# First-layer scores by four row tiles, column-tiled projections, token-wise expert sums, a restack through outside memory, and a new order

## The edit

Four heads, rather than two, go through one `sa` or `sb` step of the first layer, each in a row tile of its own; they take four banks at once, and the eight banks are now one pool. The self scores' second pass has no mask products: GpSimd zeroes the exponentials instead (`causal`). The projection `p0` is cut from one tile of 96 columns and one of 32 into four of 32. The expert sums have tokens on the rows, with bias rows added by GpSimd (`xb`), so `mo` and `bk` are gone. The restack writes six transfers to memory outside the core (`out0`) and reads four back (`back0`). Waits that another wait already covers are left out, and the scheduler has new durations, a charge for changing the tiling, and a preference for staying in one.

```diff
 
-POOLS = {"bank": 6, "sums": 1, "moe": 1, "page": 29, "stage": 2, "slot0": 2, "slot1": 5, "probs": 3, "X": 6, "ctx": 6,
-         "V0": 2, "V1": 2, "negmax": 4, "rr": 2, "pair": 4, "norm": 16, "front": 1, "turn": 1, "A": 2, "B": 3}
-MOST = 10
-BRIEF = ("S", "mhl", "F", "G", "yT", "br", "X1")
-PERIOD = 20000
+POOLS = {"bank": 8, "sums": 1, "moe": 1, "page": 29, "stage": 2, "slot0": 2, "slot1": 5, "probs": 3, "X": 6, "ctx": 6,
+         "V0": 2, "V1": 2, "negmax": 4, "rr": 2, "pair": 4, "norm": 16, "front": 1, "hold": 2, "turn": 1, "A": 4, "B": 4}
+MOST = 8
+BRIEF = ("S", "mhl", "G", "yT", "br", "X1")
+PERIOD = 15000
 SWITCH = 40000
 SP_ISSUE = 600
 LANDING = 2600
+TURN = 97
+STICK = 2000
+CLAIM = True
 LATENCY = {"PE": 260, "ACT": 220, "DVE": 170, "POOL": 170, "SP": 0}
-STACK0 = 12
+WRITE = 3200
+READ = 4500
 STACK1 = 3
...
         self.end = None
+        rows = name in ("sa", "sb") and key[1] < 2
+        tall = name in ("pk", "pv") and key[1] == 1
+        self.mode = "rows" if rows else "columns" if name in ("va", "su", "p0") else "half" if tall or name == "w0" else ""
...
@@ -347,7 +360,12 @@
             best = None
             for e in LATENCY:
                 starts = []
+                claim = None
+                if e == "PE" and CLAIM and strict:
+                    claim = min((prio[s] for s, r in ready[e].items() if s.mode == "rows" and r <= at[e] and open_at(s, strict, True) is not None), default=None)
                 for s, r in ready[e].items():
+                    if claim is not None and prio[s] > claim and any(x == "bank" for x, _ in s.take):
+                        continue
                     free = open_at(s, strict) if s.take else 0.0
                     if free is not None:
                         starts.append((max(r, free, at[e]), s))
@@ -356,7 +374,8 @@
                 first = min(t for t, _ in starts)
                 if best is None or first < best[0]:
                     def rank(item):
-                        return prio[item[1]] + (SWITCH if item[1].table and item[1].table != table else 0)
+                        return prio[item[1]] + (SWITCH if item[1].table and item[1].table != table else 0) + (
+                            STICK if e == "PE" and item[1].mode != mode else 0)
                     best = (first, e, min((x for x in starts if x[0] <= first + 1), key=rank)[1])
             if not best and strict:
                 strict = False
...
             s.begin = now
             at[e] = now + s.ns + (1283 if s.table and s.table != table else 0)
+            if e == "PE":
+                begins = "" if s.name in ("w0",) or s.name == "sa" and s.key[1] == 0 else s.mode
+                at[e] += TURN * (begins != mode)
+                mode = s.mode
...
-            def stack0(b, a, i):
-                k = inst("slot0", b, a)
-                for c in range(NC):
-                    for s, v in still(sp, "lo0", b, c):
-                        sp.wait_ge(s, v)
-                if first(sp, "slot0"):
-                    sp.wait_ge(s_fill0, 1)
+            def out0(b, i):
+                for s, v in still(sp, "lo0", *latest("lo0", [(b, c) for c in range(NC)])):
+                    sp.wait_ge(s, v)
+                if first(sp, "pads"):
+                    sp.wait_ge(s_ones, 1)
+                    for tile in hold:
+                        for n in (0, 1):
+                            dst = tile[n, :, 3, :, :]
+                            src = slot0[1][0][0:64, :, :].rearrange("p c n -> p (c n)").bitcast(F32)
+                            sp.dma_start(dst, src).then_inc(s_pads, 16)
+                k = inst("hold", b)
                 if i == 0:
-                    vacated(sp, "slot0", b, a)
+                    vacated(sp, "hold", b)
                 hi, lo = stage_hi[inst("stage", b, "0")], stage_lo[inst("stage", b, "0")]
                 for term in range(3):
                     part = lo if term == 2 - i else hi
-                    for j in range(4):
-                        row = 32 * (2 * a + i) + D0 * j
-                        dst = slot0[i][k][32 * j + D0 * term:32 * j + D0 * term + D0, :, :]
-                        sp.dma_start(dst.bitcast(F32), part[row:row + D0, :, :].bitcast(F32)).then_inc(s_stack0[i][k], 16)
+                    src = part[64 * i:64 * i + 64, :, :].rearrange("p c n -> p (c n)").bitcast(F32)
+                    sp.dma_start(hold[k][i, :, term, :, :], src).then_inc(s_held[i][k], 16)
+
+            def back0(b, a, i):
+                k = inst("slot0", b, a)
+                for s, v in still(sp, "out0", b, i):
+                    sp.wait_ge(s, v)
+                if first(sp, "padded"):
+                    sp.wait_ge(s_pads, 32 * len(hold))
+                if i == 0:
+                    vacated(sp, "slot0", b, a)
+                src = hold[inst("hold", b)][i, NC * a:NC * a + NC].rearrange("j t d n -> (j t d) n")
+                sp.dma_start(slot0[i][k][:, :, :].rearrange("p c n -> p (c n)").bitcast(F32), src).then_inc(s_stack0[i][k], 16)
 
...
+            def causal(b, c):
+                for s, v in still(pool, "ex", *latest("ex", [(b, 0, 4 * c + j) for j in range(4)])):
+                    pool.wait_ge(s, v)
+                e = probs[inst("probs", b, 0, c)]
+                for at0 in (0, S):
+                    view = e[:, :, at0:at0 + P]
+                    ins = pool.affine_select(out=view, in_=view, compare_op=ALU.is_ge, fill=0.0, base=0,
+                                             pattern=[[0, 4], [1, P]], channel_multiplier=-1)
+                return ins
+
...
 
                 vacated(pe, "bank", *tag)
                 return bank(*tag)
+
+            def begin_four(name, b, a, heads):
+
+                def released(h):
+                    return max((PLAN.rank[use][1] for use in PLAN.prev["bank", (b, name, a, h)]), default=-1)
+                for h in sorted(heads, key=released, reverse=True):
+                    vacated(pe, "bank", b, name, a, h)
+                return [bank(b, name, a, h) for h in heads]
 
...
-                pe.matmul(dst[0:96, 0:S], col("wqkq", c * 96, 96), page(b, "xT", 0)[:, :], start=True, stop=True)
+                for x in range(3):
+                    pe.matmul(dst[32 * x:32 * x + 32, 0:S], col("wqkq", c * 96 + 32 * x, 32), page(b, "xT", 0)[:, :], start=True, stop=True,
+                              tile_position=(0, 32 * x), skip_group_check=True)
                 return pe.matmul(dst[96:P, 0:S], col("wk1", c * 32, 32)[0:CC], page(b, "cT", 0)[0:CC, :], start=True, stop=True,
...
-            def sa(b, a, p):
+            def sa(b, a, c):
                 if a > 1:
-                    return sa1(b, a, p)
-                for s, v in still(pe, "stack0", b, a, 0):
-                    pe.wait_ge(s, v)
-                for s, v in still(pe, "stack0", b, a, 1):
-                    pe.wait_ge(s, v)
+                    return sa1(b, a, c)
+                for i in (0, 1):
+                    for s, v in still(pe, "back0", b, a, i):
+                        pe.wait_ge(s, v)
                 if first(pe, "weights1"):
                     pe.wait_ge(s_w[1], 16)
+                heads = range(4 * c, 4 * c + 4)
+                four = begin_four("sa", b, a, heads)
+                if first(pe, "bias_product"):
                     for x in (0, 1):
-                        ins = pe.matmul(acc_sums[:, 0:C], col(f"bv{x}").to_broadcast([P, P]), col("wp"), start=x == 0, stop=x == 1)
+                        ins = pe.matmul(four[3][:, 0:C], col(f"bv{x}").to_broadcast([P, P]), col("wp"), start=x == 0, stop=x == 1)
                     ins.then_inc(s_product, 1)
-                    pe.wait_ge(s_fill0, 1)
-                pair = [begin(b, "sa", a, h) for h in (2 * p, 2 * p + 1)]
+                    pe.wait_ge(s_bias, 1)
                 if a == 0:
-                    mask_diagonal(pair, mask_qk)
+                    for dst in four:
+                        for t in range(T):
+                            pe.matmul(dst[:, 2 * t * P:2 * t * P + P], identb[:, :], mask_qk[:, :], start=t == 0, stop=False,
+                                      skip_group_check=True)
                 for t in range(T):
                     keys = P if a == 0 and t == 0 else S
                     to = (0, P)[t] if a == 0 else t * S
-                    for dst, h in zip(pair, (2 * p, 2 * p + 1)):
+                    for dst, h in zip(four, heads):
                         ins = pe.matmul(dst[:, to:to + keys], strip(0, b, a, h, 24)[:, t * P:(t + 1) * P],
                                         strip(1, b, a, h, 24)[:, 0:keys], start=a == 1, stop=True, tile_position=(32 * (h % 4), 0),
                                         skip_group_check=True)
                 return ins
-
...
-            def sb_(b, a, p):
+            def sb_(b, a, c):
                 if a > 1:
-                    return sb1(b, a, p)
-                for s, v in still(pe, "rows", b, a, p // 4):
-                    pe.wait_ge(s, v)
```

(79 more changed lines are left out.)

210 lines of the change are left out of this document (110 added, 100 removed).

## The computation

```python
x = x + xattn0(layernorm(x), ctx)   # 16 heads of width 8: causal self attention plus cross attention, one output projection
x = x + ffn0(layernorm(x))          # 15 experts, top 3, and one shared expert; relu
x = x + xattn1(layernorm(x), ctx)   # 16 heads of width 32: self attention, MLP, then cross attention, MLP
x = x + ffn1(layernorm(x))          # 64 small experts, top 8, and two shared ones; silu

def xattn0(x, c):
    q, k, v = heads(x @ Wq + bq), heads(x @ Wk + bk), heads(x @ Wv + bv)
    y = softmax(where(causal, q k^T / sqrt(8), -inf)) v
    qc, kc, vc = heads(x @ Wcq + bcq), heads(c @ Wck + bck), heads(c @ Wcv + bcv)
    y = y + softmax(qc kc^T / sqrt(8)) vc
    return y @ Wp + bp
```

## Where the time went without the edit

| | |
|---|---|
| time, median of 3 runs | 1287.8 us (1284.38 to 1289.4) |
| the profiled execution's own time | 1295.12 us |
| its span | 1293.4 us |
| mean granted clock of TensorE | 0.951 |
| TensorE (PE) busy, matmuls | 1165.7 us (90%), 9212 |
| TensorE weight loads (PEld) | 841.2 us (65%) |
| VectorE (DVE) busy | 714.5 us (55%) |
| ScalarE (ACT) busy | 719.6 us (56%) |
| GpSimd (POOL) busy | 278.4 us (22%) |
| share of TensorE in the chain that ended last | 75% |

### Profiler output for the unedited kernel

How to read it: one execution, slowest core, us unless ns; L and a number is a source line. 1 busy time by engine, 2 the same in 40 slices (tenths; PEclk the granted TensorE clock), 3 DMA queues, 4 the chain that set the end, 5 groups by cost and what they waited for, 6 DMA issues and landing times.

```text
span 1293.4 us, 25269 instructions
## 1 busy us (share of the span) xinstructions
PE 1165.7 (90%) x9212; PEld 841.2 (65%) x9212; DVE 714.5 (55%) x1957; ACT 719.6 (56%) x1467; POOL 278.4 (22%) x479
## 2 busy tenths in 40 slices
PE   3697979998989999899999998899999979889887
PEld 1444647667667656766676776667777767667666
DVE  2424727638638756764486636665575374264442
ACT  1143443654754665576657875476766547555553
POOL 1301211132132113212320132201333322121020
PEclk9996988989999999999999999899999989989798
DMA  5203134244035413626134143333352352233322
GB/s 188 36 5 79 35 79 95 50 87 121 12 69 137 100 23 88 167 58 174 39 75 120 47 109 76 85 93 96 75 140 59 88 145 63 76 101 94 91 78 62
DMA packets 45115, 110.45 MB, mean 85 GB/s; under 512 B 14784, under 2 KB 20032, under 8 KB 44736
## 3 DMA queue, kind: packets, MB, share of 16 engines
q1 hardware_dynamic: 33472, 71.07, 24.2%
q0 software_dynamic: 11520, 37.76, 10.0%
HBM read 43.76 MB, written 1.05 MB: 35 GB/s over the span
## 4 chain that ended last, share of the span: by engine, by line
PE 75%; DVE 6%; SPq 5%; DMA 5%; ACT 4%; issue 4%; POOL 1%; DVEq 0%; POOLq 0%; ACTq 0%
PE bank L1030 10%; PE acc_moe L1042 8%; PE bank L921 5%; PE acc_sums L1090 5%; PE bank L968 5%; PE bank L945 4%; PE bank L882 4%; PE bank L1058 4%; PE bank L860 4%; PE bank L909 4%; SPq L615 3%; PE bank L869 3%; DMA t_pair<-in_pieces 2%; SPq L602 2%; PE bank L1080 2%
## 5 line engine op out<-in xcount | busy, mean ns | idle before, releaser
L1387 DVE TENSOR_REDUCE t_negmax<-bank 128x2 f32<-128x512 f32 x384 | 250.2, 687 | 116.5 <-PE bank L860 60.5
L1207 ACT ACTIVATE t_probs<-bank 128x512 f32<-128x512 f32 (+1 forms) x512 | 260.6, 571 | 79.9 <-PE bank L909 50.9
L1258 ACT ACTIVATE t_page<-bank,t_resident 128x256 f32<-128x256 f32 x288 | 130.2, 476 | 124.5 <-PE bank L1036 103.6
L1030 PE MATMUL bank<-t_page,t_pair 128*128 128x256 f32 x576 | 181.3, 414 | 10.4 <-DMA t_pair<-in_pieces 9.4
L1490 DVE TENSOR_TENSOR t_page<-bank,t_page 128x256 f32<-128x256 f32 x248 | 100.5, 422 | 102.8 <-ACT t_page L1258 95.6
L1042 PE MATMUL acc_moe<-t_page,t_pair 128*128 128x256 f32 x576 | 146.0, 383 | 0.4 <-DVE t_page L1490 0.4
L882 PE MATMUL bank<-t_slot1k,t_slot1q 96*128 96x256 f32 x512 | 116.1, 331 | 17.9 <-DMA t_slot1k<-t_stage_hi 9.1
L773 POOL DMA_DIRECT2D t_pair<-in_pieces x144 | 79.5, 554 | 210.5 <-PE acc_moe L1042 207.3
L1036 PE MATMUL bank<-t_CS,t_pick 128*128 128x256 f32 x248 | 123.4, 498 | 0.0
L1030 PEld LDWEIGHTS bank<-t_page,t_pair 128*128 128x128 f32 x576 | 96.2, 202 | 32.3 <-DMA t_pair<-in_pieces 13.9
L1042 PEld LDWEIGHTS acc_moe<-t_page,t_pair 128*128 128x128 f32 x576 | 101.9, 191 | 14.3 <-issue 1.4
(11 more groups left out here) (150 smaller groups left out, 1812.6 us busy)
## 6 DMA issues: line engine op xcount, KB each, us to landing
t_pair<-in_pieces POOLq DMA_DIRECT2D x144, 256.0 KB, 3.8
t_slot1q<-t_stage_hi SPq DMA_DIRECT2D x128, 128.0 KB, 2.3
t_slot1k<-t_stage_hi SPq DMA_DIRECT2D x128, 128.0 KB, 2.4
t_slot1q<-t_stage_lo SPq DMA_DIRECT2D x64, 128.0 KB, 2.4
t_slot1k<-t_stage_lo SPq DMA_DIRECT2D x64, 128.0 KB, 2.4
t_slot0q<-t_stage_hi SPq DMA_DIRECT2D x128, 32.0 KB
t_slot0k<-t_stage_hi SPq DMA_DIRECT2D x128, 32.0 KB
t_resident<-in_resident SPq DMA_DIRECT2D x2, 1866.5 KB, 11.2
```

The lines of the kernel that those rows point to most:

```text
L1030: ins = pe.matmul(dst[:, 0:S], expert(b, m, e)[:, 0:C], page(b, "xT", (1, 6)[m])[:, :], start=True, stop=True)
L1207: return act.activation(probs[inst("probs", b, a, h // 4)][:, h % 4, 0:n], bank(b, "sb", a, h)[:, 0:n], ACT.Exp, scale=scale)
L1258: return act.activation(page(b, "G", m, e)[:, :], bank(b, "eu", m, e)[:, 0:S], f, bias=col(bias, e, 1))
L1387: return dve.tensor_reduce(to[:, 0:T, x], src[:, :].rearrange("p (t n) -> p t n", t=T), AX.X, ALU.max, negate=True)
```

## Measured

The kernel now needs 6.5% less time.

The changed kernel takes 1208.25 us (median of 4 runs, 1197.42 to 1213.13) against 1288.6 us before on the same chip: ratio 0.9347, 95% interval 0.9305 to 0.9389, that is 80.4 us less.

The account below looks back on a forecast made before the run. TensorE, busy 1165.7 of 1293.4 us, was taken to bound the kernel. Savings of 13 us an element, 103 us over eight, and 10 us at the start gave 1288 - 103 - 10 = 1175 us, 8 in 10 between 1130 and 1225.

Parts of the forecast that it names:

- projection: First-layer projection, 1.5 us a chunk: four column tiles side by side leave about 0.7 us, so four chunks save 3.1 us.
- masks: Self scores' second pass: dropping the mask products saves 8 x 0.32 = 2.6 us of TensorE for each batch element.
- expert sums: Token-wise sums stream the same columns at the same cost; dropping two transposes after them saves about 0.8 us an element.
- a pair's share halves: First-layer scores, four row tiles side by side: self scores save 3.0 us and cross scores 3.4 us for each element.
- The start: TensorE's 19.2 us wait for 48 small copies: ten larger transfers through outside memory take about half, 10 us saved.
- Remaining idle time stays: TensorE's other idle time was allowed to stay as it is, despite the longer score chain, four-bank demand and tiling switches.
- The slower side: TensorE waits behind VectorE and ScalarE, about 1 us for each of 128 groups: adds 128 us, near 1303 us; slower 0.07.

Follow-up runs that it names:

- the unchanged work: Changed kernel with only the issue order of the four heads' products altered, head by head, serving as its second measurement on that chip: 1207.36 us, ratio 0.9338.

## Looking back

### Why the prediction was right, and where its terms were off

The kernel was forecast at 1175 us, between 1130 and 1225, because TensorE sets the pace and loses work; it took 1208.25 us, 80.4 us less than before instead of 113. Its main mechanism held; that the time came out so near is in part luck. Three terms that were to bring 52 us (projection, masks, expert sums) brought about 3, and 18 us that nobody had forecast stood in for some of them.

- **Main cause.** Four row tiles at once: 56.7 us, against a gain of 80.4 us. With the two pairs of heads of each first-layer score step kept apart by a product in the whole array the kernel took 1274.6 us, and 1217.9 us with the same added product ahead of all four. A group of four holds TensorE for 0.44 us, and a pair had held it for 0.43 us. The prediction had said that a pair's share halves, 51 us in all; this was right.
- **The step that failed: the projection.** The prediction took 3.1 us off each element, 25 us in all, from "four column tiles side by side". It was worth nothing: 49.6 us of busy time in its two lines after, 48.5 before. The column tile of 64 rows did not run beside those of 128 rows: for the first element the three ran from 9.16 to 10.16 us and the fourth from 10.16 to 11.15. When the fourth product was given 128 rows (of the tokens in place of the context), all four started within 0.02 us, and TensorE's busy time fell by 24.5 us. The Trainium skill, TensorEngine Tiling (Array Packing), Key Properties, states that a change of the tiling mode, not of the tile alone, drains TensorE, and its list under Available Configurations keeps 128x32 and 64x32 apart. The trace agrees: the fourth product began when the three were over, at 10.16 us.
- **The masks were mis-sized.** 21 us were forecast for the mask products of the second pass; with them put back on TensorE the kernel took 1215.9 us, 7.7 to 8.6 us more. The forecast took 0.32 us for a pair, and eight mask products for four heads in one go hold TensorE for 0.54 us, less than twice that: 17 us in 32 groups. Of these only 10.2 us showed in TensorE's busy time, against the unchanged work on the same chip.
- **The token-wise expert sums were taken to cost nothing more, with 6 us saved by the transposes that go.** The transposes went (6.7 us of busy time), but the sums' line rose from 146.0 to 150.2 us, and that of the bias products from 11.8 to 19.0 us. Together 164.5 us before and 169.2 after: 5 us more, not 6 us less. This is read from the traces alone; the sums were not put back, the lines of TensorE overlap at their edges, and a part of the 5 us may be the lower granted clock (0.939 against 0.951).
- **The start had the right size for another reason.** 10 us were forecast because larger transfers were to take half the time. The wait for the restacked rows did fall from 19.2 to 8.7 us, but it ended no earlier, at 40.76 us against 39.64 before, and the restack for the first heads took 18.2 us from its first transfer, against 18.0. The wait is shorter because TensorE makes the second element's projection in it, from 21.75 us; before, that began at 66.07 us. With the old rules of ordering the wait was 9.9 us, so they aren't the reason; what moved the work forward was not tried.
- **Two gains were not forecast.** Waits that others cover: with them made again the kernel took 1214.6 us, 7.2 us above the 1207.4 us that the unchanged work took on that chip, and TensorE's idle time rose by 8.8 us with its busy time as it was. The order: with the old rules of ordering 1218.7 us, 11.3 us more.
- **"Remaining idle time stays" was too simple.** Idle time fell by 17.2 us in all, about 10 of them at the start. And what TensorE loses can come back in part as idle time: with all four products of the projection side by side, 24.5 us less work was worth 10.2 us of span at the most. The chain of work that ended last fits this: TensorE's share in it went from 75% to 64%, and VectorE's from 6% to 15%. In the same way work that is added fills idle time: with the pairs apart 65.2 us more cost 56.7 us by the medians.
- **The slower side** (TensorE waiting about 1 us for the banks of each of 128 groups) did not come: the three largest waits of these groups are 11.1, 7.0 and 6.5 us in all.

The four effects that were undone one at a time, 57, 8 to 9, 7 and 11 us, come near 80 us together, but each was measured with the others in place, so their sum is no proof that nothing else acts.

### What to carry to other kernels

Before counting on side-by-side tiles, look at the shape of every product of the group: here the one with another number of rows ran by itself, and padding such a product with zero rows (not tried here: the run that showed it read other data) may be worth more than the cutting of the others. When the other engines work for more than half of the span, as here, expect a part of what is taken off the busiest one to come back as idle time. A wait that got shorter is a gain of the thing waited for only if it also ended earlier: look at the time at which it ended. An experiment that is to undo side-by-side work has to be seen undoing it in the timeline: a change of the order of issue alone did not.

### What the runs showed of the hardware that was not expected

- The order of issue within a group of four row tiles did not matter: with both products of a tile issued back to back, the first products of the four tiles (128 columns) still started within about 20 ns of each other and the second ones (256 columns) 0.16 us later, and the kernel took 1207.4 us against 1208.25 us. Whether TensorE or something ahead of it changed the order isn't shown.
- TensorE's granted clock fell with the change, from 0.951 to 0.939 in the mean, and was 0.921 with the shorter projection, 0.930 with the pairs apart and 0.948 with the old rules of ordering. A mean of 0.939 means the lower level of 1.2 GHz for 2 x 0.061 x 1203.2 = 147 us of the span, against 127 us before. (This leaves out the start, where the rows give the granted clock as 1.00 although the three projection products, x6 in the timeline, took 1.07 us at 9.16 us and 0.63 us at 70.39 us.) Near 318 us after the change the same eight products went from 1.22 to 2.27 us, at a granted clock of 1.00 from 311.8 to 313 us and of 0.50 from 318 to 322 us:

```profile
311.85 1.22 PE L997 MATMUL bank<-t_slot1q,t_slot1k 98*128 98x256 f32 x8 [0.30 <-DMA t_slot1q<-t_page]
313.73 0.44 PE L870 MATMUL bank<-t_ident,t_page 128*128 128x128 f32 x2 [0.66 <-DVE t_page L1405]
314.86 0.51 PE L945 MATMUL bank<-t_slot0k,t_slot0q 24*128 24x256 f32 x8 [0.69 <-DVE t_negmax L1452]
...
319.66 2.27 PE L997 MATMUL bank<-t_slot1q,t_slot1k 98*128 98x256 f32 x8
```

  Before it fell, the engine had stood idle for 0.66 and 0.69 us between its products. Whether the denser products or the waits between them brought the lower level more often was not tried and stays open; by an estimate from these two figures, about 10 us of the gain that was missed lie there (half of 147 less 127 us).
